# A post-norm decoder layer: score copies without a scale tile, and new instruction orders where the batches and the experts end

**Profiler page.** One profiled execution on the slowest core, in us unless ns is written; L12 is line 12 of the kernel. 1 busy time (PEld: TensorE's weight loads), 2 busy tenths in 40 slices (PEclk: granted clock), 3 DMA queues, 4 the chain that ended last, 5 costly groups with the idle time before them and its releaser, 6 DMA issues.

```text
span 469.9 us, 21014 instructions
## 1 busy us (share of the span) xinstructions
PE 425.2 (90%) x7874; PEld 338.1 (72%) x7874; DVE 349.7 (74%) x1671; ACT 267.6 (57%) x655; POOL 258.6 (55%) x375
## 2 busy tenths in 40 slices
PE   8889999999999999999999999998757999999950
PEld 6666777777777778777778777776546787777750
DVE  4466667888888888888888898886773476777751
ACT  4456667667777667777667777667352333344400
POOL 5422355665566655666655666653463055666763
PEclk9999999999999999999999999999885999999995
DMA  4800000110010110010111000000005133344100
GB/s 134 271 15 15 14 25 15 31 33 25 26 39 26 31 32 28 25 38 26 31 31 28 28 24 15 24 18 25 19 25 168 36 94 107 91 116 116 35 22 15
DMA packets 25719, 22.50 MB, mean 48 GB/s; under 512 B 3606, under 2 KB 21072, under 8 KB 25620
## 3 DMA queue, kind: packets, MB, share of 16 engines
q1 hardware_dynamic: 23284, 16.96, 12.4%
q0 software_dynamic: 2336, 4.20, 2.9%
HBM read 12.13 MB, written 9.58 MB: 46 GB/s over the span
## 4 chain that ended last, share of the span: by engine, by line
PE 69%; ACT 13%; issue 10%; POOL 4%; DVE 3%; POOLq 0%; ACTq 0%; DVEq 0%
PE banks L598 25%; PE banks L654 13%; PE banks L606 7%; PE banks L880 7%; ACT arena L908 7%; PE banks L862 5%; ACT arena L907 4%; PE banks L591 4%; PE banks L837 2%; PE banks L666 2%; ACT arena L1042 1%; POOL out_x L525 1%; PE banks L567 1%; POOL rs L516 1%; PE banks L846 1%
## 5 line engine op out<-in xcount | busy, mean ns | idle before, releaser
L1186 DVE TENSOR_REDUCE mx<-banks 128x8 f32<-128x1024 f32 x64 | 78.0, 1220 | 20.9 <-PE banks L606 20.9
L441 POOL TENSOR_TENSOR rs<-ve,minus_half 128x1 f32<-128x1 f32 x32 | 18.2, 570 | 106.1 <-DVE ve L1153 106.1
L937 ACT ACTIVATE arena<-banks 128x1024 f32<-128x1024 f32 x64 | 62.1, 1021 | 17.1 <-PE banks L606 17.1
L654 PE MATMUL banks<-arena,V 128*32 128x128 f32 x2048 | 69.6, 276 | 1.1 <-ACT arena L937 0.9
L907 ACT ACTIVATE arena<-banks,first_half 128x512 f32<-128x512 f32 x64 | 44.1, 689 | 46.1 <-PE banks L606 46.1
L1042 ACT ACTIVATE arena<-banks,b1T 128x321 f32<-128x321 f32 x64 | 33.8, 528 | 56.3 <-PE banks L862 55.2
L654 PEld LDWEIGHTS banks<-arena,V 128*32 128x32 f32 x2048 | 51.9, 109 | 10.8 <-issue 6.1
L525 POOL DMA_INDIRECT out_x<-ot,idx x40 | 40.5, 1012 | 21.3 <-DVE ot L1490 12.9
L598 PE MATMUL banks<-x1T,CE 32*128 32x128 f32 x1024 | 38.5, 287 | 4.4 <-ACT arena L908 0.6
L472 POOL DMA_INDIRECT expert_in<-x,sidx x32 | 35.2, 1100 | 10.7 <-issue 5.8
L598 PE MATMUL banks<-QE,kT 32*128 32x128 f32 x1024 | 37.5, 282 | 3.3 <-DVE mx L1186 1.3
(11 more groups left out here) (175 smaller groups left out, 1027.4 us busy)
## 6 DMA issues: line engine op xcount, KB each, us to landing
w_sb<-in_L_ffn_W SPq DMA_DIRECT2D x16, 256.0 KB
expert_in<-zeros SPq DMA_DIRECT2D x10, 266.5 KB, 3.7
EB<-expert_in SPq DMA_DIRECT2D x8, 325.0 KB
X<-in_x SPq DMA_DIRECT2D x32, 64.0 KB, 1.9
C<-in_ctx SPq DMA_DIRECT2D x32, 64.0 KB, 2.6
out_x<-fb SPq DMA_DIRECT2D x32, 64.0 KB
out_x<-ot,idx POOLq DMA_INDIRECT x40
b2b<-in_L_ffn_b SPq DMA_DIRECT2D x1, 512.0 KB
```

The source lines that it names most:

```text
L654: mm = pe.matmul(bank(name)[VW * s:VW * (s + 1), half * P:(half + 1) * P], V[:, h, :], scored[:, h // NA, h % NA, :], start=q == 0, stop=q ...
L937: nc.scalar.activation(P2[b % 2][:, 2 * half:2 * half + 2].rearrange("p j a t -> p j (a t)"), pair("s2t", half), ACT.Exp, scale=SCALE).the ...
L1186: v.tensor_reduce(mx[b % 2][:, 8 * half:8 * half + 8].rearrange("p (j a) -> p j a", a=NA), pair("s2", half).rearrange("p j (a t) -> p j a ...
```

**Starting point.**

| | us |
|---|---|
| median of three runs | 472.72 |
| the profiled execution's own time | 471.62 |
| its span in the profile | 469.9 |
| TensorE matmul busy | 425.2 (90%) |
| VectorE busy | 349.7 (74%) |
| ScalarE busy | 267.6 (57%) |
| GpSimd busy | 258.6 (55%) |
| TensorE busy from 200 to 300 us | 98.25 of 100 |
| TensorE busy from 340 to 350 us, 350 to 360 us | 7.04, 4.77 of 10 |

**Task.**

```python
# 1: causal linear attention, 16 heads of 8
q, k = relu(q) + 1e-6, relu(k) + 1e-6          # q, k, v = x @ qkv_w.T + qkv_b
kv, k_cum = cumsum(k (x) v), cumsum(k)          # along the tokens
out = (q . kv) / max(q . k_cum, 1e-6)
x = layernorm(x + out @ out_w.T + out_b)
# 2: attention to the context, 16 heads of 8, only where |i - j| <= 64
attn = softmax(where(dist > 64, -inf, q . k * 8**-0.5))
x = layernorm(x + (attn @ v) @ W_proj.T + b_proj)
# 3: one expert of eight per token, 641 tokens at most for each
top1 = argmax(softmax(x @ wg)); rank = place of the token among its expert's
y = gelu(x[slots] @ W1 + b1) @ W2 + b2          # invalid tokens give 0
x = layernorm(x + y * score * valid)
```

**Patch.**

`DRAIN` falls from 33 to 30: the steps 30 to 32 are written out too, on the four compute engines, and the order of the operations from there on is a new one. In `op_s1e` the two copies of the first 64 columns (`W2C`) lose the scale tile `first_half` (1 for the first 64 rows, 0 for the others) from the third batch on: they write only the first 64 rows, and the other rows keep the zeros that the first two batches left in the two buffers. Two waits move: `fbs_ready` from `op_res2` to `op_ve2`, and `op_lg3` waits for `oh_ready` ahead of `cand`. For the last expert all roots come earlier, its tiles 1 to 4 are summed without a scaling between, and the remainder rows are summed before the last scaling.

```diff
-    DRAIN = 33
+    DRAIN = 30
...
             def op_s1e(b, half):
+
                 act.wait_ge(s1_full, b + 1)
...
-                nc.scalar.activation(to[:, :, :, 0:W2C], at_bank[:, :, :, 0:W2C], ACT.Relu, scale=first_half[:])
+                if b < 2:
+                    nc.scalar.activation(to[:, :, :, 0:W2C], at_bank[:, :, :, 0:W2C], ACT.Relu, scale=first_half[:])
+                else:
+                    nc.scalar.activation(to[0:W2C, :, :, 0:W2C], at_bank[0:W2C, :, :, 0:W2C], ACT.Relu)
                 nc.scalar.activation(to[:, :, :, W2C:P], at_bank[:, :, :, W2C:P], ACT.Relu).then_inc(s1_out[half], 1)
...
# GpSimd, the order behind the loop (a part)
-            op_scatter(B - 6)
-            op_pow2(B - 4)
-            op_x2(B - 4)
             op_pow2(B - 3)
             op_x2(B - 3)
+            op_scatter(B - 6)
             op_scatter(B - 5)
...
# TensorE, the order behind the loop (a part)
+            op_t1(B - 1)
+            op_o2(B - 5)
+            op_pv2(B - 3)
+            op_y2T(B - 4)
             op_x2T(B - 6)
-            op_y2T(B - 4)
+            op_cT(B - 1)
             op_lg(B - 7)
             op_y1T(B - 1)
-            op_cT(B - 1)
             op_lg(B - 6)
             op_o1(B - 1)
             op_t2(B - 3)
+            op_o2(B - 4)
             op_mxT(B - 2)
...
# ScalarE, the order behind the loop (a part)
-            op_p1(B - 2)
-            op_fb(B - 5)
-            op_yx2(B - 2)
...
+            op_p1(B - 2)
+            op_yx2(B - 2)
+            op_y2Te(B - 3)
+            op_x2Te(B - 5)
+            op_x2Te(B - 4)
             op_lexp(B - 6)
...
# VectorE, the order behind the loop (a part)
+            op_mx1(B - 2)
+            op_den1(B - 1)
+            op_mx0(B - 2)
+            op_rec1(B - 1)
+            op_res2(B - 5)
+            op_n1(B - 1)
...
             op_mx1(B - 1)
             op_mx0(B - 1)
-            op_res2(B - 4)
             op_rec2(B - 2)
-            op_st2(B - 4)
+            op_fbs(B - 4)
             op_n2(B - 2)
-            op_mv2(B - 4)
             op_mxh(B - 1)
...
# GpSimd and VectorE, the last expert
             root(second)
+            root(third)
             scatter(second, [0])
-            root(third)
+            root_rest()
             scatter(second, [1])
-            scatter(third, [0])
-            root_rest()
-            scatter(third, [1])
+            scatter(third, [0, 1])
             scatter_rest()
...
-                if c in (1, 3):
-                    scaled(2 * E - 2 + c // 2)
+                if c == 1:
+                    scaled(2 * E - 2)
+            scaled(2 * E - 1)
+            rest_summed(rest_mark)
             scaled(2 * E)
-            rest_summed(rest_mark)
```

More of the change, by code:

```diff
@@ L485, in _ @@
                 at(op_scatter, n - 8)
+            op_xb(B - 3)
+            op_pow1(B - 4)
+            op_x1(B - 4)
+            op_xb(B - 2)
+            op_pow2(B - 8)
+            op_x2(B - 8)
+            op_QE(B - 2)
+            op_x1b(B - 5)
+            op_v2(B - 2)
+            op_pow1(B - 3)
+            op_x1(B - 3)
+            op_QE(B - 1)
+            op_pow2(B - 7)
+            op_x1b(B - 4)
+            op_x1b(B - 3)
+            op_x2(B - 7)
+            op_v2(B - 1)
+            op_xb(B - 1)
+            op_scatter(B - 10)
+            op_scatter(B - 9)
+            op_pow1(B - 2)
+            op_x1(B - 2)
+            op_pow2(B - 6)
             op_x1b(B - 2)
+            op_x2(B - 6)
+            op_pow2(B - 5)
+            op_x2(B - 5)
             op_pow1(B - 1)
             op_x1(B - 1)
-            op_pow2(B - 5)
+            op_scatter(B - 8)
+            op_pow2(B - 4)
             op_x1b(B - 1)
-            op_x2(B - 5)
+            op_x2(B - 4)
             op_scatter(B - 7)
-            op_scatter(B - 6)
-            op_pow2(B - 4)
-            op_x2(B - 4)
             op_pow2(B - 3)
             op_x2(B - 3)
+            op_scatter(B - 6)
             op_scatter(B - 5)
@@ L786, in _ @@
                 at(op_s1, n)
+            op_y1T(B - 4)
+            op_lg(B - 10)
+            op_xT(B - 2)
+            op_o2(B - 8)
+            op_o1(B - 4)
+            op_qkv(B - 2)
+            op_cT(B - 4)
+            op_t2(B - 6)
+            op_mxT(B - 5)
+            op_s2t(B - 5)
+            op_rk(B - 10)
+            op_x1T(B - 4)
+            op_pv1(B - 3)
+            op_s2(B - 4)
+            op_y2T(B - 7)
+            op_t1(B - 3)
+            op_x2T(B - 9)
+            op_pv2(B - 5)
+            op_s1(B - 2)
+            op_y1T(B - 3)
+            op_lg(B - 9)
+            op_xT(B - 1)
+            op_o2(B - 7)
+            op_o1(B - 3)
+            op_t2(B - 5)
+            op_qkv(B - 1)
+            op_mxT(B - 4)
+            op_cT(B - 3)
+            op_s2t(B - 4)
+            op_x1T(B - 3)
+            op_rk(B - 9)
+            op_pv1(B - 2)
+            op_s2(B - 3)
+            op_t1(B - 2)
+            op_x2T(B - 8)
+            op_y2T(B - 6)
+            op_pv2(B - 4)
+            op_s1(B - 1)
+            op_y1T(B - 2)
+            op_o2(B - 6)
+            op_lg(B - 8)
+            op_o1(B - 2)
+            op_cT(B - 2)
+            op_mxT(B - 3)
+            op_t2(B - 4)
+            op_s2t(B - 3)
+            op_rk(B - 8)
+            op_x1T(B - 2)
+            op_pv1(B - 1)
+            op_s2(B - 2)
+            op_x2T(B - 7)
+            op_y2T(B - 5)
+            op_t1(B - 1)
+            op_o2(B - 5)
+            op_pv2(B - 3)
+            op_y2T(B - 4)
             op_x2T(B - 6)
-            op_y2T(B - 4)
+            op_cT(B - 1)
             op_lg(B - 7)
             op_y1T(B - 1)
-            op_cT(B - 1)
             op_lg(B - 6)
@@ L795, in _ @@
             op_t2(B - 3)
+            op_o2(B - 4)
             op_mxT(B - 2)
-            op_o2(B - 5)
             op_s2t(B - 2)
@@ L805, in _ @@
             op_y2T(B - 3)
-            op_o2(B - 4)
             op_t2(B - 2)
+            op_x2T(B - 4)
             op_o2(B - 3)
+            op_y2T(B - 2)
             op_lg(B - 5)
-            op_y2T(B - 2)
             op_mxT(B - 1)
             op_s2t(B - 1)
+            op_lg(B - 4)
             op_rk(B - 5)
@@ L815, in _ @@
             op_pv2(B - 1)
-            op_x2T(B - 4)
+            op_rk(B - 4)
+            op_x2T(B - 3)
             op_t2(B - 1)
-            op_x2T(B - 3)
-            op_lg(B - 4)
             op_y2T(B - 1)
             op_lg(B - 3)
+            op_o2(B - 1)
             op_x2T(B - 2)
-            op_o2(B - 1)
             op_lg(B - 2)
-            op_rk(B - 4)
             op_rk(B - 3)
+            op_rk(B - 2)
             op_x2T(B - 1)
             op_lg(B - 1)
-            op_rk(B - 2)
             op_rk(B - 1)
@@ L999, in _ @@
                 at(op_yx2, n - 3)
-            op_fb(B - 7)
-            op_fb(B - 6)
+            op_s1e0(B - 3)
+            op_s1e1(B - 3)
+            op_mxTe(B - 5)
+            op_CE(B - 4)
+            op_p0(B - 5)
+            op_p1(B - 5)
+            op_yx1(B - 3)
+            op_y2Te(B - 7)
+            op_x2Te(B - 9)
+            op_yx2(B - 5)
+            op_lexp(B - 10)
+            op_s1e1(B - 2)
+            op_s1e0(B - 2)
+            op_mxTe(B - 4)
+            op_CE(B - 3)
+            op_lexp(B - 9)
@@ new lines, in _ @@
+            op_p0(B - 4)
+            op_p1(B - 4)
+            op_yx1(B - 2)
+            op_y2Te(B - 6)
+            op_x2Te(B - 8)
+            op_yx2(B - 4)
+            op_s1e0(B - 1)
+            op_s1e1(B - 1)
+            op_mxTe(B - 3)
+            op_fb(B - 10)
+            op_CE(B - 2)
+            op_p0(B - 3)
+            op_lexp(B - 8)
+            op_p1(B - 3)
+            op_fb(B - 9)
+            op_yx1(B - 1)
+            op_y2Te(B - 5)
+            op_x2Te(B - 7)
+            op_yx2(B - 3)
@@ L1003, in _ @@
+            op_y2Te(B - 4)
             op_x2Te(B - 6)
-            op_y2Te(B - 4)
             op_CE(B - 1)
             op_mxTe(B - 2)
+            op_fb(B - 8)
+            op_p0(B - 2)
             op_lexp(B - 7)
-            op_p0(B - 2)
-            op_lexp(B - 6)
-            op_p1(B - 2)
-            op_fb(B - 5)
-            op_yx2(B - 2)
-            op_x2Te(B - 5)
-            op_y2Te(B - 3)
+            op_p1(B - 2)
+            op_yx2(B - 2)
+            op_y2Te(B - 3)
+            op_x2Te(B - 5)
@@ L1015, in _ @@
+            op_x2Te(B - 4)
+            op_lexp(B - 6)
             op_y2Te(B - 2)
             op_mxTe(B - 1)
+            op_fb(B - 7)
             op_lexp(B - 5)
-            op_fb(B - 4)
             op_p0(B - 1)
             op_p1(B - 1)
+            op_fb(B - 6)
+            op_yx2(B - 1)
+            op_fb(B - 5)
+            op_x2Te(B - 3)
+            op_lexp(B - 4)
+            op_y2Te(B - 1)
+            op_x2Te(B - 2)
+            op_lexp(B - 3)
+            op_fb(B - 4)
+            op_lexp(B - 2)
@@ L1021, in _ @@
             op_fb(B - 3)
[L1022 to L1025, removed]
+            op_x2Te(B - 1)
```

(188 more changed lines are left out.)

**Predicted.** TensorE sets the loop's step of about 10 us, together with ScalarE's four score copies; behind the loop, waits on single batches count. 472.7 - 3 - 3 - 0.6 = 466.1 us; predicted 466.0 us, range 461.5 to 470.0.

**After the run.** The kernel now needs 1.7% less time.

The changed kernel takes 463.58 us (median of 10 runs, 462.55 to 467.24), the kernel before on the same chip 471.87 us (10 runs, 470.81 to 474.2): a ratio of 0.9832, 95% interval 0.9805 to 0.9859. That is 8.3 us less by the medians (471.87 - 463.58); the ratio on record is not the quotient of the two medians (0.9824), and by it the gain is 7.9 us, 6.7 to 9.2 by its interval. The profiled execution of the changed kernel took 465.6 us (span 463.8), 2.0 us above its median, so its trace shows a little less than the whole gain.

A forecast was written before the change was run, and what follows sets the result against it.

The forecast's parts named there:

- The copies: Loop over the batches: two of ScalarE's four score copies lose 0.09 us each; TensorE gains 0.1 us a step, 3 us.
- The end of the batches: Behind the loop: new order removes 1.4 us of a wait and, as an estimate, as much again elsewhere; 3 us together.
- the step that failed: End of batches: VectorE's transposes waited 1.47 us for a ScalarE copy queued behind a blocked fallback copy; 1.4 us gained.
- a clause of an estimate: End of batches: new order keeps scatters out of GpSimd's way, named beside the estimate of another 1.4 us.
- The last expert: At the end: earlier roots and remainder overlap part of VectorE's 1.44 us wait; GpSimd still issues all scatters; 0.6 us.
- The way to the other side: TensorE gains nothing in the steps; last batch's later division delays the last attention 1.2 us: 474 us; slower 0.04.
- the two larger terms: Forecast gains of 3 us from the loop's score copies and 3 us from the work behind the loop.

**Why the prediction was right in its sum, and where its reason was wrong.**

**The main cause.** The kernel takes 8.3 us less (463.58 against 471.87 us) for two reasons of about equal size. Taking the scale tile off half of ScalarE's score copies, and nothing else, gave 468.58 against 472.46 us: 3.9 us (2.3 to 4.8 by the interval of its ratio). The new order at the end of the batches, and nothing else, gave 468.19 against 472.46 us: 4.3 us (2.6 to 5.5). The last expert's new order adds 0.6 us by the traces. That these parts are what the change gains is shown by runs; why the new order gains is shown in part only.

**The copies: right, in size and in mechanism.** The prediction said that TensorE waits in each step for four score copies of ScalarE, that two of them get 0.09 us shorter each, and that TensorE, nearly the limit itself, can take 0.1 us of that, 3 us in 30 steps. The copy fell from 689 to 587 ns, the step from 10.05 to 9.94 us (30 x 0.11 = 3.3 us), and TensorE's weight load, which had waited 9.2 us in all for these copies, waits 0.9 us. The rest of ScalarE's gain could not be had: TensorE is now busy 99.58 of the 100 us from 200 to 300, where it was busy 98.25. What counts is the tile and not the rows: 64 rows take 587 ns and 128 rows 585. By the Trainium skill's page "ScalarE: Activation LUTs", section "What ACT_TABLE_LOAD costs", each operand with one number per partition adds about 93 ns; the trace agrees, with 91 ns before (689 - 598) and 102 ns after (689 - 587).

**The end of the batches: the size 1 us low, the reason wrong.** The prediction took 3 us here, half of it because ScalarE's copy of the second attention's result of the last batch but one stood "queued behind a fallback copy that could not start". This is the step that failed. The fallback copy had run at 335.11 us; the copy started at 338.62 because its data were late: it came 2.84 us after the matmuls that make them had started, where 1.14 us is what the changed kernel shows. With the fallback copy moved out of the way in the old order, the copy was still 2.77 us behind the matmuls' start, the end of the batches was as long as before (40.05 against 40.10 us), and the time stayed within its noise (471.17 against 472.46 us, ratio interval 0.9948 to 1.0004). That the term still came out near its size was luck: the wait was real and went away (the cast behind it waits 0.40 instead of 1.93 us), but with the scatters and not with the fallback copy.

What goes with the shortening of the end of the batches from 40.10 to 35.90 us, as far as the runs show it:

- Scatters no longer run beside the second attention's matmuls of the last batch but one. The prediction had this only as a clause of an estimate. In the kernel before two scatters ran at 335.67 and 337.07 us, beside matmuls that started at 335.78; the result was 1.70 us late, and VectorE's cast of the last batch's maxima, which waits behind it, started 1.93 us after its data instead of 0.40. Moving these two scatters to a later place in the old order brought the result on time (copy 1.15 us after the start, cast after 0.72 us) and made that of the last batch 1.67 us late, beside which they then ran; the kernel took 472.48 against 472.69 us. Moving one of them ahead in the new order made the result 0.65 us later, and the end of the batches 0.83 us longer (36.83 against 36.00). So a scatter beside these matmuls did hold their result back; but the times of the last two kernels (468.85 and 468.19 us, ratios 0.9932 and 0.9914) are too near each other to show it.
- The second attention's scores of the same batch came 0.83 us after their modelled end, beside the scatter at 323.28 us; in the changed kernel 0.05 us, with no scatter there. This is read from the two traces; no run moved that scatter alone.
- The transposed scores of that batch ran at half of TensorE's clock before, 2.09 us (the granted clock was 0.50, the lower of its two levels, from 329.09 to 332.50 us), and at the full clock after, 1.17 us. In each of the six traces in the old order one of the last two such stages took 2.09 us; in all three traces in the new order both took 1.17 us. From 325 to 335 us TensorE was busy 7.52 of 10 us before, at a mean granted clock of 0.83, and 8.16 after, at 1.00:

```profile
325.00:335.00 10.00, 7.52 (x114) 5.51 (x107) 7.78 (x51) 5.06 (x17) 3.29 (x5) 0.83 0.07 19
```

```profile
325.00:335.00 10.00, 8.16 (x154) 6.07 (x153) 8.93 (x60) 5.45 (x19) 7.08 (x9) 1.00 0.07 22
```

The first line is the kernel before, the second the changed one; behind the stretch stand its length, the busy us (and instructions) of TensorE, its weight loads, VectorE, ScalarE and GpSimd, then the granted clock, the DMA share and GB/s.

In the traces these three items are 1.5 us (the cast's wait), 0.8 us and 0.9 us, 3.2 of the 4.2 us. The last batch bears them out: counted from its first score copy, its second-attention scores start 2.31 us earlier than before (15.06 against 17.37 us), and its cast 3.84 us earlier (19.39 against 23.23). The remaining 1 us is not assigned. No run took the new order of one engine alone. And none of the four small edits in the old order gained anything that can be measured: the fallback copy moved (ratio 0.9976), the projection moved (0.9996), filler matmuls in TensorE's pauses (0.9999), and the two scatters moved (0.999).

How much of the gain goes with the clock is open, and it may be more than the 0.9 us. In the executions of the new order without the new copies the mean granted clock was 0.972 to 0.975, in the 13 of the kernel before beside them 0.957 to 0.970 (medians 0.974 and 0.964). In another 25 executions of the kernel before, the ten at 0.957 to 0.962 have a median of 473.8 us and the nine at 0.969 to 0.973 one of 471.35: about 2.2 us for 0.01. By this estimate some 2 us of the 4.3 go with the clock. No run holds the clock fixed, so whether the shorter waits bring the higher clock, or the clock the shorter end, is not shown. With the copies alone the clock stayed at 0.959 to 0.970, so their 3.9 us are not of this kind.

**The last expert: right.** The prediction took 0.6 us; the tail behind the last second-layer matmul fell from 11.89 to 11.26 us, and the last scaling no longer waits 1.44 us for its root. Only 0.6 of 1.44 us count; GpSimd's scatters, about 1 us each, still follow one another to the end, as the prediction said.

**The way to the other side did not come.** It was that TensorE would gain nothing in the steps and that the last batch's first division, now behind both reductions of the batch before, would delay the last attention: 474 us. The step got 0.11 us shorter. And the last batch's second-attention scores started 15.06 us after its first score copy (329.83 against 314.77), where before it was 17.37 us (334.33 against 316.96).

**The sum.** Predicted were 466.0 us from 472.7, that is 6.7 less; measured were 8.3 less. The difference lies in the two larger terms, each about 1 us low by the runs that did one part alone (3.9 against 3, 4.3 against 3), and within their intervals.

**What to carry to other kernels.**

Where two engines nearly share the limit, the gain of a shorter instruction is capped by the idle time of the other engine, and that cap stands in the trace: TensorE was idle for 1.75 of 100 us, about 0.17 us in each step of 10 us, and the step got 0.11 us shorter for 0.2 us less on ScalarE. The wait of its weight load, about 0.3 us a step (9.2 us in 32 batches), is no such cap: the matmuls of that line waited only 4.4 us in all. When a reader starts late, compare its start with the start of the same matmuls elsewhere in the trace before blaming what stands ahead of it in its own queue: here the reader was free, and the matmuls' result was late. At the end of a pipeline a transfer issued beside the last dependent stages can have a price (here 0.65 to 1.70 us in the trace), and moving it helps only if it does not land beside the next such stage. And where executions of one kernel differ by some us, set their times beside their granted clock before a gain is put down to an order of instructions.

**What the runs showed of the hardware that was not expected.**

A scatter issued by GpSimd can hold back the results of matmuls that run beside it: by 1.70 us with two scatters in the kernel before, 1.67 us with the same two beside the last batch, 0.65 us with one in the new order. In these places, and at the reduction that was 0.83 us late, the reader started 0.24 to 0.58 us after the last scatter beside the matmuls had ended (324.62 against 324.38 us, 338.62 against 338.04, 349.02 against 348.54, 335.97 against 335.50), so in these places the delay went with the scatter's end. The matmuls' ends in the trace do not show it; it is seen from when the reader starts. The Trainium skill's page "Perfetto Trace Analysis", section "Tensor Engine Instruction (MATMUL, LD_WEIGHTS)", says that TensorE's reported end is estimated and not observed; the trace agrees, with readers up to 1.76 us behind it (338.62 against 335.78 + 1.08).

A scatter does not always do so. In a step of the kernel before, a transpose ended inside a scatter (183.38 us, the scatter from 183.03 to 184.15), and ScalarE's copy of it started 0.03 us later:

```profile
183.03 1.12 POOL L472 DMA_INDIRECT expert_in<-x,sidx  x1 [0.17 <-issue]
...
183.05 0.33 PE L591 MATMUL banks<-ident,y 128*128 128x128 f32 x1
...
183.41 0.27 ACT L900 COPY y2T<-banks 128x128 f32<-128x128 f32 x1 [0.52 <-PE banks L591]
```

How a scatter holds a result back, and what decides whether it does, stays open.

The half clock did not fall in the same place in every trace with the old order: on the transposed scores of the last batch but one (2.09 us) in the kernel before and with the copies alone, on those of the last batch when the second projection was moved. The end of the batches then took 40.10, 40.03 and 42.04 us (318.34 to 360.38). These are one trace each of slightly different kernels, so whether the edit or the execution decides the place is open.

Not all that was gained at the end of the batches reached the experts. Before, they started 9.28 us after the first of the 56 matmuls ahead of them (366.34 - 357.06), right behind these matmuls, which took 9.44 us (the granted clock was 0.50 from 357 to 362 us). After, the matmuls took 8.11 us, but the experts started 9.64 us behind the first of them (360.31 - 350.67): TensorE now stood idle for 1.53 us until the load of the experts' rows released it (`EB<-expert_in`).
